# Routing casts moved from ahead of the threshold search into two waits of VectorE, and four GpSimd subtractions tied to the search rounds

## What was changed

Seven instructions of VectorE that fill `info` leave `ve_route`: four (tile numbers, the high and the middle part of the score, and the remainder between them) now stand in `ve_info_high`, after `equal`, ahead of the wait for the first ranks; three (partition numbers, the second remainder and the low part) stand in `ve_info_low`, ahead of the wait for the second ranks. The memset of `cur` moves ahead of the two casts of constants. GpSimd's four pieces of `w1_l` for expert 0 each get one more wait: piece n waits until both `flag` halves of round n are made.

```diff
--- before.py
+++ after.py
@@ -1053,7 +1053,7 @@
         def every_expert(ap):
             return ap[:, :, :].to_broadcast([P, NTILE, E])
 
-        N_ROUTE = 5 + 6
+        N_ROUTE = 5 + 1
 
         def ve_route(ve):
 
@@ -1072,18 +1072,30 @@
             step(nc.vector.tensor_reduce(rt_sum[:, :, :], rt_exp[:, :, :], AX_X, ALU.add))
             step(nc.vector.reciprocal(rt_inv[:, :, :], rt_sum[:, :, :]))
             step(nc.vector.tensor_tensor(score[:, :, :], rt_exp[:, :, :], every_expert(rt_inv), ALU.mult))
+            nc.vector.memset(cur[:, :, :], 0.0)
             nc.vector.tensor_copy(ones_b[:, :], moe_f32[:, 0:P])
-            nc.vector.tensor_copy(upper_b[:, :], moe_f32[:, P:2 * P])
+            step(nc.vector.tensor_copy(upper_b[:, :], moe_f32[:, P:2 * P]))
+
+        def ve_info_high(ve):
+            def step(n, ins):
+                ins.then_inc(S["rt_step"], 1)
+                ve.wait_ge(S["rt_step"], N_ROUTE + n)
+
             tiles = moe_f32[:, 3 * P + ST + 1:3 * P + ST + 1 + NTILE].rearrange("p (t o) -> p t o", o=1)
             nc.vector.tensor_copy(info[:, :, :, 0], tiles.to_broadcast([P, NTILE, E]))
+            step(1, nc.vector.tensor_copy(info[:, :, :, 2], score[:, :, :]))
+            step(2, nc.vector.tensor_tensor(score_r1[:, :, :], score[:, :, :], info[:, :, :, 2], ALU.subtract))
+            step(3, nc.vector.tensor_copy(info[:, :, :, 3], score_r1[:, :, :]))
+
+        def ve_info_low(ve):
+            def step(n, ins):
+                ins.then_inc(S["rt_step"], 1)
+                ve.wait_ge(S["rt_step"], N_ROUTE + n)
+
             part = moe_f32[:, 3 * P + ST + 1 + NTILE:].rearrange("p (t o) -> p t o", o=1)
             nc.vector.tensor_copy(info[:, :, :, 1], part.to_broadcast([P, NTILE, E]))
-            nc.vector.memset(cur[:, :, :], 0.0)
-            step(nc.vector.tensor_copy(info[:, :, :, 2], score[:, :, :]))
-            step(nc.vector.tensor_tensor(score_r1[:, :, :], score[:, :, :], info[:, :, :, 2], ALU.subtract))
-            step(nc.vector.tensor_copy(info[:, :, :, 3], score_r1[:, :, :]))
-            step(nc.vector.tensor_tensor(score_r2[:, :, :], score_r1[:, :, :], info[:, :, :, 3], ALU.subtract))
-            step(nc.vector.tensor_copy(info[:, :, :, 4], score_r2[:, :, :]))
+            step(4, nc.vector.tensor_tensor(score_r2[:, :, :], score_r1[:, :, :], info[:, :, :, 3], ALU.subtract))
+            step(5, nc.vector.tensor_copy(info[:, :, :, 4], score_r2[:, :, :]))
 
         def ac_route(ac):
             ac.wait_ge(S["rt_step"], 2)
@@ -1122,7 +1134,7 @@
 
         def pe_threshold(pe):
 
-            pe.wait_ge(S["rt_step"], N_ROUTE - 1)
+            pe.wait_ge(S["rt_step"], N_ROUTE)
             with pe.Fori(0, ROUNDS) as n:
                 for t in range(NTILE):
                     if t % (NTILE // 2) == 0:
@@ -1154,6 +1166,7 @@
 
             step(nc.vector.tensor_tensor(above[:, :, :], score[:, :, :], every_tile(cur), ALU.is_gt))
             step(nc.vector.tensor_tensor(equal[:, :, :], score[:, :, :], every_tile(cur), ALU.is_equal))
+            ve_info_high(ve)
             ve.wait_ge(S["sel_out"], 2)
             step(nc.vector.tensor_reduce(count[:, :], ps_m[0][:, 0:P].rearrange("p (t e) -> p e t", t=NTILE),
                                          AX_X, ALU.add))
@@ -1162,6 +1175,7 @@
                                          every_tile(room), ALU.is_lt))
             step(nc.vector.tensor_tensor(tied[:, :, :], early[:, :, :], equal[:, :, :], ALU.mult))
             step(nc.vector.tensor_tensor(chosen[:, :, :], tied[:, :, :], above[:, :, :], ALU.add))
+            ve_info_low(ve)
             ve.wait_ge(S["slot_out"], 1)
             step(nc.vector.scalar_tensor_tensor(slot_1[:, :, :].rearrange("p t e -> p (t e)"), ps_m[1][:, 0:P], 1.0,
                                                 tok(chosen), ALU.add, ALU.mult))
@@ -1368,6 +1382,8 @@
             for n in range(4):
                 half = slice((n % 2) * 512, (n % 2 + 1) * 512)
                 po.wait_ge(S["w1_hi"], 4 * e + n + 1)
+                if e == 0:
+                    po.wait_ge(S["flag_ready"], 2 * n + 2)
                 ins = nc.gpsimd.tensor_tensor(w1_l[:, n // 2, half], w1e[:, n // 2, half],
                                               w1_h[:, n // 2, half].bitcast(F32), ALU.subtract)
             ins.then_inc(S["w1_lo"], 1)
```

## What the kernel has to compute

```python
N = B * S                                       # 2048
k = max(MIN_CAPACITY, ceil(N * CAPACITY_FACTOR / E))   # 512
xt = x.reshape(N, D)
scores = jax.nn.softmax(xt @ Wr, axis=-1)       # N x 8
G, idx = jax.lax.top_k(scores.T, k)
X_in = xt[idx]
h = jax.nn.gelu(jnp.einsum('ekd,edh->ekh', X_in, W1) + b1[:, None, :], approximate=False)
X_e = jnp.einsum('ekh,ehd->ekd', h, W2) + b2[:, None, :]
contrib = (G[..., None] * X_e).reshape(E * k, D)
out = jnp.zeros((N, D), dtype=x.dtype).at[idx.reshape(-1)].add(contrib)
```

## Where the time went without the edit

| what | us |
|---|---|
| median of 3 runs (lowest, highest) | 979.02 (977.69, 979.81) |
| the profiled execution's own time | 979.38 |
| its span in the trace | 977.6 |
| first `score` instruction (L1069) to first `cand` (L1098), starts | 712.87 to 717.50 |
| first `cand` to `above` (L1155), starts: the ten rounds | 717.50 to 748.29 |
| VectorE idle until TensorE's first ranks / second ranks | 1.38 / 1.27 |
| ScalarE's cast of expert 0's W1 (L1322), four in a row | 717.73, for 2.18 |
| end of the gather to first matmul of expert 0 | 769.20 to 773.66 |

### One profiled run, no edit

One profiled execution on the slowest core, in us unless ns is written; L12 is line 12 of the kernel. 1 busy time (PEld: TensorE's weight loads), 2 busy tenths in 40 slices (PEclk: granted clock), 3 DMA queues, 4 the chain that ended last, 5 costly groups with the idle time before them and its releaser, 6 DMA issues.

```text
span 977.6 us, 17867 instructions
## 1 busy us (share of the span) xinstructions
PE 841.3 (86%) x7077; PEld 608.6 (62%) x7077; DVE 663.2 (68%) x1501; ACT 387.9 (40%) x594; POOL 456.9 (47%) x403
## 2 busy tenths in 40 slices
PE   6888877989999999999999979998733499999995
PEld 4555444545665665665665656666622399999985
DVE  4664468787798798798698687683266466666441
ACT  1322122324624624624524413423110266666662
POOL 4444234544536536536435334152320467777742
PEclk9998789989999999999999978989955599999998
DMA  9320543443443443443443335240050135545531
GB/s 288 123 61 12 199 167 131 141 150 109 149 164 117 160 168 115 161 168 112 159 140 112 127 129 195 91 148 11 33 183 0 44 114 130 135 130 130 135 71 22
DMA packets 47696, 120.57 MB, mean 123 GB/s; under 512 B 4736, under 2 KB 33920, under 8 KB 39424
## 3 DMA queue, kind: packets, MB, share of 16 engines
q1 hardware_dynamic: 41472, 111.06, 33.5%
q0 software_dynamic: 6144, 8.39, 4.8%
HBM read 111.05 MB, written 8.39 MB: 122 GB/s over the span
## 4 chain that ended last, share of the span: by engine, by line
PE 59%; DVE 21%; issue 7%; POOL 6%; ACT 4%; DMA 1%; POOLq 0%; SPq 0%; DVEq 0%
PE row_scores L437 9%; PE ps_v L525 8%; PE row_scores L1289 5%; PE ps_m L543 4%; PE ps_v L1306 4%; PE ps_r L1306 4%; DVE probs L683 3%; DVE row_max L653 3%; PE ps_v L407 3%; PE ps_m L414 3%; PE ps_r L507 2%; DVE attnT_C L692 2%; PE key_scores L457 2%; PE key_scores L1289 2%; PE ps_m L535 2%
## 5 line engine op out<-in xcount | busy, mean ns | idle before, releaser
L972 POOL TENSOR_TENSOR probs<-probs 128x512 f32<-128x512 f32 x128 | 162.0, 1272 | 112.2 <-ACT probs L841 89.4
L841 ACT ACTIVATE probs<-probs 128x1024 f32<-128x1024 f32 x64 | 67.7, 1057 | 233.1 <-DVE probs L683 233.0
L660 DVE CUSTOM_DVE_ANT_0 row_scores<-row_scores,bias_q 128x256 f32<-128x256 f32 x256 | 100.6, 453 | 38.3 <-PE row_scores L437 38.1
L838 ACT ACTIVATE probs<-key_scores 128x1024 f32<-128x1024 f32 x64 | 65.6, 1025 | 125.6 <-PE key_scores L453 124.9
L653 DVE TENSOR_REDUCE row_max<-row_scores 128x4 f32<-128x1024 f32 x64 | 78.1, 1221 | 48.3 <-PE row_scores L437 48.2
L683 DVE TENSOR_TENSOR probs<-key_scores,bias_k 128x1024 f32<-128x1024 f32 x64 | 77.8, 1215 | 7.5 <-PE key_scores L453 7.3
L437 PE MATMUL row_scores<-k_op_a,q_op_A 32*128 32x256 f32 x512 | 77.1, 420 | 6.4 <-DVE q_op_C L669 5.9
L437 PE MATMUL row_scores<-k_op_c,q_op_C 32*128 32x256 f32 x512 | 75.3, 413 | 4.9 <-DVE row_max L660 4.9
L453 PE MATMUL key_scores<-q_op_C,k_op_c 32*128 32x256 f32 x512 | 77.9, 424 | 0.4 <-DVE q_op_C L669 0.4
L453 PE MATMUL key_scores<-q_op_A,k_op_a 32*128 32x256 f32 x512 | 74.8, 411 | 0.0
L1371 POOL TENSOR_TENSOR w_l<-w1e,w_h 128x512 fp32r<-128x512 f32 x32 | 52.4, 1668 | 42.6 <-ACT w_h L1322 42.6
(11 more groups left out here) (242 smaller groups left out, 2160.0 us busy)
## 6 DMA issues: line engine op xcount, KB each, us to landing
bias_q<-in_bias_q SPq DMA_DIRECT2D x32, 1024.0 KB, 5.0
bias_k<-in_bias_k SPq DMA_DIRECT2D x32, 1024.0 KB, 5.0
w1e<-in_w1e SPq DMA_DIRECT2D x8, 1024.0 KB, 5.1
w2e<-in_w2e SPq DMA_DIRECT2D x8, 1024.0 KB, 6.7
k_op_a<-in_k_a SPq DMA_DIRECT2D x32, 128.0 KB, 2.3
mask_int<-in_mask SPq DMA_DIRECT2D x8, 512.0 KB, 5.7
v_op_A<-in_v_a SPq DMA_DIRECT2D x8, 512.0 KB, 5.4
w<-in_w SPq DMA_DIRECT2D x2, 1024.0 KB, 10.4
```

The source lines that it names most:

```text
L660: ins = nc.vector.tensor_tensor_reduce(row_scores[:, j, qt * SEQ:(qt + 1) * SEQ], row_scores[:, j, qt * SEQ:(qt + 1) * SEQ], bias_q[:, m % ...
L841: nc.scalar.activation(of, of, ACT.Exp).then_inc(exp_done, 1)
L972: nc.gpsimd.tensor_tensor(both[:, :, 0, :], both[:, :, 0, :], both[:, :, 1, :], ALU.add).then_inc(blocks_summed, 1)
```

## Timing with the edit

Run time stayed within half a per cent, down by 0.47%.

The changed kernel takes 972.13 us, median of 7 runs (969.18 to 976.33), beside 977.69 us for the kernel before, median of 7 runs (974.73 to 979.81). The ratio is 0.9953 with a 95% interval of 0.9932 to 0.9974, which of 977.69 us is 4.6 us less, between 2.5 and 6.6 (the two medians alone lie 5.6 us apart). The profiled execution of the changed kernel took 976.33 us and its span is 974.5 us, 3.1 us less than the span before.

A forecast was written before the change was run, and what follows sets the result against it. The prediction took one serial chain of VectorE and TensorE, from scores to gather, to bound the kernel between the layers and the first expert. It summed 2.2 + 1.1 - 0.1 = 3.2 us to 975.8 us, range 974.2 to 977.6.

The forecast's parts named there:

- the term for GpSimd: Search rounds beside GpSimd's four pieces: about 1.8 us lost instead of 2.94, piece 0 holding round 1's second half; 1.1 us gained.
- the step from the trace's microseconds to the time: From the routing to the whole kernel: the 3.2 us summed from trace stages come off the time, giving 975.8 us.
- The serial chain sets the time here: Between the layers and the first expert: one VectorE and TensorE chain binds; what shortens it moves everything behind it.
- 2.2 us from the casts leaving: Start of the search: without the seven `info` instructions the first candidates start near 715.3 instead of 717.50, 2.2 us less.
- 0 to 0.1 us back ahead of the first ranks: Wait for the first ranks: four moved instructions, up to 1.44 us, go into a 1.38 us wait; loss 0 to 0.1 us.
- The sum: Whole kernel: 2.2 from the casts + 1.1 from GpSimd - 0.1 at the first ranks = 3.2 us, giving 975.8 us.
- The way to the other side: Search rounds: each piece holds candidates and next flags, 5.6 us lost instead of 2.94; TensorE's clock 1 us later; about 979.6 us.

## Afterwards

### Why the prediction was right in its direction and wrong in its size

The changed kernel is faster because VectorE and TensorE, which work in one chain from the scores to the first gather, get through the routing in 39.94 us instead of 43.80. Of that, 2.03 us come from the seven `info` instructions leaving the start of the search, and 1.84 us from GpSimd no longer running its four pieces back to back beside the search. Moved alone, the casts shortened the routing by 2.03 us; added alone, GpSimd's waits shortened it by 2.91 us. With the whole change in place and 19 needless casts added ahead of the search, which made the routing 44.05 us long, the time was that of the kernel before within what the timing can tell (ratio 0.9992, 0.9977 to 1.0007). The forecast was 975.8 us (974.2 to 977.6); measured were 972.13 us, outside the range, and a ratio of 0.9953, 4.6 us less (2.5 to 6.6), where 3.2 were forecast. Two steps failed: the term for GpSimd, 1.1 us where 1.84 were gained, and the step from the trace's microseconds to the time.

- **The serial chain sets the time here.** Right: 3.87 us gained between the copy of logits and `onehot` shorten the trace by as much, but for 0.15 us in the experts behind it and 0.61 us of difference in the layers ahead.
- **2.2 us from the casts leaving.** Measured 2.03. VectorE waits 0.25 us between the last cast and the first `cand`, the same 0.25 us that stood behind the last `info` instruction. The sum had the candidates start 0.1 us behind the cast's end; with the wait it would have said 717.50 - (715.21 + 0.25) = 2.04.
- **0 to 0.1 us back ahead of the first ranks.** Measured 0.01: `count` follows `equal` after 1.67 us in place of 1.66. The other three instructions left 0.40 us of their wait idle.
- **GpSimd's loss falls from 2.94 to 1.8 us.** This is the term of the sum that was mis-sized: it fell to 1.08, so the gain was 1.84 and not 1.1 us. Two sizes were off. A piece alone takes 1.26 us and not the 1.4 us that the train of four suggested (5.58 / 4), which held VectorE's turns in between; so the pieces that start behind the flags end about when the next candidates begin, and cost nothing, where 0.1 to 0.2 us a round had been allowed. And piece 0, which started amid round 1's flags, held the second flag half of round 1 for 1.08 us, not up to 1.35. That it would be that half and that round was right: with every piece put off by one round, the half took its normal time and the rounds 27.84 us.
- **The sum.** With 2.03 + 1.84 it is 3.87 us, 0.7 more than forecast, of which the trace kept 3.7 behind the copy of logits.
- **The way to the other side** had every piece holding candidates and flags, and TensorE back at full clock 1 us later in the first expert. Neither came: pieces 1 to 3 held nothing, and TensorE's 128x512 matmuls fell from 0.63 to 0.40 us 6.1 us after the first of them before, and 6.2 us after.
- **The step from the trace to the time.** This is where the number missed most. The median came 3.7 us below the forecast: 1.3 of them were in the start, 0.7 in the sum, and 1.7 are the difference of the medians (5.6) beyond the 3.87 us of the traced routing. The mis-sized term alone would have left the time in the range (979.02 - 3.87 = 975.15). The prediction started from 979.02 us, a median of 3 runs, and set a range of 3.4 us. The kernel before gave 977.69 us over 7 runs and 976.5 and 977.28 us over 16 and 23 later ones, so the start was 1.3 us and more too high. And one execution differs from another by more than the change is worth: the changed kernel took 969.18 to 976.33 us, the kernel before 974.29 to 979.97 us in 23 executions on one chip, and the copy of logits, ahead of which nothing was changed, lies between 707.27 and 713.20 us in eight traces. The earlier ones go with a higher granted clock of TensorE (1.00 is full speed): in the stretch from 50 to 100 us it was 0.86 and 0.87 in the two traces with 712.59 and 713.20 us, 0.93 in the two with 709.41 and 710.53, and 0.97 in the four with 707.27 to 708.78. The last two of these sets are from two different chips, so part of this can be the chip.

One thing stays open: what the time gained beyond the traced stages. "By the trace" is what each trace is shorter than the first trace of the kernel before from the copy of logits to the end; "by the ratio" is what the timed runs gave, in us:

| kernel | by the trace | by the ratio (95%) |
|---|---|---|
| the change, first measurement | 3.7 | 4.6 (2.5 to 6.6) |
| the change, second measurement | 3.7 | 6.4 (4.6 to 8.3) |
| the change, each GpSimd piece tied one round later | 5.6 | 7.2 (5.7 to 8.9) |
| the casts moved, without GpSimd's waits | 2.6 | 3.7 (2.2 to 5.2) |
| GpSimd's waits, without the casts moved | 3.0 | 3.0 (1.6 to 4.5) |
| the change and 19 needless casts | -0.2 | 0.8 (-0.7 to 2.2) |
| the kernel before against itself | 0.1 | 0.5 (-1.1 to 2.0) |

Only in the second and third rows does the trace's gain lie below the interval, by 0.9 us and by less than 0.1. The excess goes in part with the granted clock. In the second measurement the mean clock over the whole execution was 0.930 (of 1.00, full speed), against 0.926 for the kernel before on the same chip. The routing ran at 0.50 throughout, so 3.7 us less of it raise the mean to about 0.928 by themselves. The rest, 0.002, would be worth about 1 us of the 2.7 if it costs what it did in the kernel before (979.3 us at 0.921, 974.5 us at 0.930); this is an estimate. Whether those executions happened to be granted more of the full clock in the layers, or a shorter kernel is granted more, or something else in the changed kernel speeds up the layers, no run tells apart, and no trace of the kernel before was taken beside those of the second to fifth rows.

### What to carry to other kernels

Work of an engine that nobody needs yet belongs in that engine's own waits for another one. Read the wait and the work from the rows; here four instructions filled a wait of 1.38 us and cost 0.01 us. Where GpSimd works beside a serial chain of short VectorE instructions, tie each of its pieces to a point of the chain behind which VectorE does what GpSimd doesn't hold; here that gave 1.84 us, and 2.95 with each piece tied one round later (30.79 to 27.84). Two parts of a change that meet in time have to be put on one time axis: the first one moved the search towards the landing of the weights, and took 1.07 us from the second (2.91 alone, 1.84 together).

And where the whole kernel varies by 5 us from one execution to the next, a difference of 4 us is read from the stages of the traces, which repeated to 0.03 us here for the search, and the range of a forecast has to allow for the start as well.

### What the runs showed of the hardware

- **What GpSimd's subtraction holds.** While a 128x512 float32 subtraction ran on GpSimd, VectorE's float32 copy of 8 elements per partition took 1.23 us instead of 0.16, its int32 OR of two SBUF tiles 0.71 instead of 0.23, a flag half up to 1.08 us more; the reduction from SBUF (0.27) and the instruction with one input in PSUM (0.20) took no more than otherwise. The Trainium skill, in "SBUF — State Buffer", section "Who interferes with whom", says that a VectorE instruction with two SBUF inputs contends with a GpSimd instruction that reads SBUF, that a copy can be held when it runs in a two-port mode, and that a reduction never is on trn2. The traces agree: the OR and the flag comparisons, with two SBUF inputs, were held, the copy was held and the reduction was not. In which mode the copy ran no trace shows.
- **They take turns by instruction.** With the casts alone moved, the four pieces ran from 713.23 to 714.91, 714.88 to 716.53, 716.49 to 717.75 and 717.71 to 718.96 us, and behind the end of each one held VectorE instruction got through (the records overlap by some hundredths of a us): the second flag half of round 1 ended at 715.40, the copy at 716.55, `cand` at 717.83, and the first flag half of round 2 at 719.45. The train of four took 5.73 us, where four pieces by themselves take 4 x 1.26 = 5.04. The Trainium skill says in "SBUF — State Buffer", section "SBUF: two separate sides", that the pair of ports is held for the whole instruction by whichever starts first; the held instructions fit that.
- **TensorE's clock in unchanged stages.** The granted clock of the stretch from 50 to 100 us was 0.86 to 0.97 (1.00 is 2.4 GHz, 0.50 is 1.2 GHz) in eight traces in which this stretch has the same instructions, and the point at which the layers end moved by 5.9 us. The traces are from more than one chip; on one chip, 23 executions of the kernel before had mean clocks of 0.921 to 0.930 and took 979.97 to 974.29 us.
